# A fused FFN and autocorrelation kernel: flag sum on TensorE, output scaled on ScalarE, x added on GpSimd

**Trace summary.** How to read it: one execution, slowest core, us unless ns; L and a number is a source line. 1 busy time by engine, 2 the same in 40 slices (tenths; PEclk the granted TensorE clock), 3 DMA queues, 4 the chain that set the end, 5 groups by cost and what they waited for, 6 DMA issues and landing times.

```text
span 958.4 us, 11140 instructions
## 1 busy us (share of the span) xinstructions
PE 868.9 (91%) x4034; PEld 444.6 (46%) x4034; DVE 640.9 (67%) x1007; ACT 298.6 (31%) x441; POOL 301.3 (31%) x401
## 2 busy tenths in 40 slices
PE   3868857899899997999979998999979998999997
PEld 3323325644365434843446343844447443653465
DVE  7578834777675795578846786667846776653444
ACT  4653504133222333133232332223322331323221
POOL 6444443034321443034430453133430343300000
PEclk9789977999989997999989999999979999899999
DMA  9735102321034101321124110431023210140003
GB/s 313 202 114 146 28 0 50 111 88 34 28 82 167 34 28 44 116 89 34 28 51 160 38 36 26 124 124 34 28 50 110 89 34 7 43 161 1 1 1 132
DMA packets 53719, 71.53 MB, mean 75 GB/s; under 512 B 37152, under 2 KB 39424, under 8 KB 53392
## 3 DMA queue, kind: packets, MB, share of 16 engines
q1 hardware_dynamic: 53648, 70.69, 23.8%
HBM read 45.51 MB, written 16.78 MB: 65 GB/s over the span
## 4 chain that ended last, share of the span: by engine, by line
PE 58%; DVE 15%; issue 11%; DVEq 7%; SPq 3%; ACT 3%; POOL 3%; DMA 0%; ACTq 0%; POOLq 0%
PE g L1066 14%; PE u L1066 13%; PE zb L1142 4%; PE g L1166 4%; PE u L1166 4%; DVEq L741 4%; DVE junk L680 4%; DVE h L725 4%; PE u L1173 3%; PE g L1173 3%; PE g L1175 3%; PE u L1175 3%; PE g L1083 2%; ACT sil L510 2%; DVE acc L737 1%
## 5 line engine op out<-in xcount | busy, mean ns | idle before, releaser
L1066 PE MATMUL g<-xt,w_h 128*128 128x512 f16 x672 | 203.3, 384 | 10.1 <-DVE w_l L911 5.5
L510 ACT ACTIVATE sil<-g,winv 128x512 f32<-128x512 f32 (+1 forms) x176 | 120.1, 683 | 268.6 <-PE g L1083 224.7
L1066 PE MATMUL u<-xt,w_h 128*128 128x512 f16 x672 | 202.0, 383 | 0.0
L725 DVE SCALAR_TENSOR_TENSOR h<-u,winv,sil 128x512 f32<-128x512 f32 x168 | 125.7, 748 | 97.8 <-ACT sil L510 83.0
L680 DVE CUSTOM_DVE_ANT_0 junk<-xn,abc 128x1024 bf16<-128x1024 f32 x112 | 155.5, 1388 | 32.2 <-issue 28.6
L439 POOL TENSOR_TENSOR ve<-mv,three 128x1 f32<-128x1 f32 x32 | 6.8, 211 | 389.6 <-DVE mv L663 339.4
L1066 PE MATMUL g<-xt,w_l 128*128 128x512 f16 x336 | 128.7, 383 | 0.0
L1066 PE MATMUL u<-xt,w_l 128*128 128x512 f16 x336 | 128.1, 381 | 0.0
L1066 PEld LDWEIGHTS u<-xt,w_h 128*128 128x128 f16 x672 | 66.3, 99 | 81.0 <-issue 3.0
L1066 PEld LDWEIGHTS g<-xt,w_h 128*128 128x128 f16 x672 | 57.2, 98 | 97.7 <-issue 35.9
L1142 PE MATMUL zb<-h,a2st 128*6 128x512 f32 (+1 forms) x352 | 70.2, 639 | 35.5 <-DVE h L725 35.5
(11 more groups left out here) (163 smaller groups left out, 1184.7 us busy)
## 6 DMA issues: line engine op xcount, KB each, us to landing
xr<-in_x SPq DMA_DIRECT2D x34, 512.0 KB, 4.7
out_x<-ob SPq DMA_DIRECT2D x32, 512.0 KB, 2.9
xf<-in_x SPq DMA_DIRECT2D x30, 512.0 KB, 3.5
raw_w<-in_w2t SPq DMA_DIRECT2D x1, 2560.0 KB
raw_w<-in_w1t SPq DMA_DIRECT2D x3, 768.0 KB, 7.9
raw_w<-in_w3t SPq DMA_DIRECT2D x3, 768.0 KB, 9.5
abc<-in_a SPq DMA_DIRECT2D x1, 2048.0 KB, 14.0
xt<-hl SPq DMA_TRANSPOSE x32, 3.4
```

Of the source, the lines that this page charges most:

```text
L510: return nc.scalar.activation(out, in_, f, **kw)
L725: stt(out=h[0:n, p % NH, :], in0=up, scalar=winv[0:n, 2 * (p // 6) + 1:2 * (p // 6) + 2], in1=sil[0:n, p % 2, :], op0=ALU.mult, op1=ALU.mu ...
L1066: o = mm(bank[:], a, x, start=opens and t == 0, stop=closes and t == len(terms) - 1)
```

**Timings so far.**

- median of 3 runs: 961.63 us (959.44 to 963.8)
- profiled execution: its time / span: 960.48 us / 958.4 us
- TensorE busy: 868.9 us (91%)
- VectorE busy: 640.9 us (67%)
- ScalarE busy: 298.6 us (31%)
- GpSimd busy: 301.3 us (31%)
- mean granted TensorE clock: 0.949
- VectorE pass over an output tile, 128x1024: 1.29 us, two per tile
- ScalarE pass over 128x1024 (normalisation): 1.24 us
- GpSimd add of 128x512 (a half-width tile): 1.27 us
- TensorE, down phase of one output tile: 7.9 us (502.41 to 510.27)

**Computes.**

```python
xn = _layernorm(x, axis=-1)                      # x: (2, 2048, 1024) f32, 4096 tokens
f = rfft(xn); corr = irfft(f * conj(f))          # autocorrelation of each token's row
weights, delay = top_k(corr, 6)                  # s: sum of xn rolled by delay, weighted
s = sum(roll(xn, delay) * softmax(weights))      #    by the softmax of the six weights
def _qlora_linear(x, wq, A, B):
    return x @ tile(wq, (1, 4)).T + (x @ A.T @ B.T) * 0.5
g = silu(_qlora_linear(silu(_qlora_linear(xn, w1q, a1, b1)) * _qlora_linear(xn, w3q, a3, b3),
                       w2q, a2, b2))             # hidden size 2752
return x + s * g
```

**Change tried.** The sum over partitions leaves GpSimd: TensorE multiplies `rest` (now bf16) with a 128x128 tile of ones into one column of the PSUM bank `mb`, behind pair 18, and VectorE reads the flag there. The last tile's projections now stand ahead of the flag's reading, in both branches. ScalarE multiplies the gated rows by the row's scale; VectorE does one operation per output tile, and GpSimd adds x, behind its work for the next group. In group 0 the fourth normalisation of group 1 moves from behind pair 20 to behind the low-rank copies. TensorE's transposes of the projections wait for the flag's reading.

```diff
-        rest = sb("rest", [P, 1], F32)
-        rest_all = sb("rest_all", [P, 1], F32)
+        rest = sb("rest", [P, 1], BF16)
+        ones_h = sb("ones_h", [P, P], BF16)
...
-        C_AT, I_AT = (5, 9), (11, 15)
+        C_AT, I_AT, FLAG_AT = (5, 9), (11, 15), 18
...
 # gpsimd
                 for q in range(4):
                     if q == 3:
-                        pool.wait_ge(rest_done, i + 1)
-                        nc.gpsimd.partition_all_reduce(rest_all[:], rest[:], P, RADD).then_inc(rall_done, 1)
                         for n in range(HN if i == 0 else 0):
                             w2_low(n)
                     if i + 1 < NG:
                         spread(i + 1, q)
                         differences(i + 1, q)
                         sums(i + 1, q)
+                for q in range(4):
+                    pool.wait_ge(prod_done, at_tile(i, q))
+                    tt(ob[q % 2][:], ob[q % 2][:], xrs[q % 2][:], ALU.add).then_inc(final_done, 1)
...
 # scalar
             def tail_shifts(i):
                 act.wait_ge(mult_done, at_pair(i, LAST - 1))
                 if i:
-                    act.wait_ge(final_done, at_tile(i - 1, 3))
+                    act.wait_ge(prod_done, at_tile(i - 1, 3))
...
             def down(i, q):
                 if i or q:
-                    act.wait_ge(final_done, at_tile(i, q - 1))
+                    act.wait_ge(prod_done, at_tile(i, q - 1))
                 for half, bank in enumerate((gb[DN[q]], ub[DN[q]])):
                     act.wait_ge(dn_ready, at_tile(i, q, 2, half + 1))
                     A(gg[:, 512 * half:512 * half + 512], bank[:], ACT.Silu).then_inc(dn_read, 1)
+                act.wait_ge(dn_read, at_tile(i, q, 2, 2))
+                A(gg[:], gg[:], scale=c_rs[:, q:q + 1]).then_inc(scaled_done, 1)
...
-                    if not last and p in NORM_AT:
+                    if not last and p in NORM_AT[:3 if i == 0 else 4]:
                         normalise(i + 1, NORM_AT.index(p))
...
                 z2_copies(i)
+                if i == 0:
+                    normalise(1, 3)
...
 # vector
             def current(i):
                 dve.wait_ge(normed, at_tile(i, 3))
                 if i:
-                    dve.wait_ge(final_done, at_tile(i - 1, 3))
+                    dve.wait_ge(prod_done, at_tile(i - 1, 3))
+                    dve.wait_ge(scaled_done, at_tile(i - 1, 3))
...
+            def tile_ready(i, q):
                 dve.wait_ge(xr_loaded[q % 2], 16 * (2 * i + q // 2 + 2))
-                dve.wait_ge(dn_read, at_tile(i, q, 2, 2))
+                dve.wait_ge(scaled_done, at_tile(i, q))
                 if i or q >= 2:
                     dve.wait_ge(stored[q % 2], 16 * (2 * i + q // 2))
-                stt(out=o[:], in0=x[:], scalar=c_mean[:, q:q + 1], in1=gg[:], op0=ALU.subtract, op1=ALU.mult)
-                drain()
-
-            def add_input(i, q):
-                x, o = xrs[q % 2], ob[q % 2]
-                stt(out=o[:], in0=o[:], scalar=c_rs[:, q:q + 1], in1=x[:], op0=ALU.mult,
-                    op1=ALU.add).then_inc(final_done, 1)
+
+            def multiply(i, q):
+                tile_ready(i, q)
+                stt(out=ob[q % 2][:], in0=xrs[q % 2][:], scalar=c_mean[:, q:q + 1], in1=gg[:], op0=ALU.subtract,
+                    op1=ALU.mult).then_inc(prod_done, 1)
...
                 z2_stack(i)
+                if not last:
+                    last_projections(i + 1)
                 dve.wait_ge(rall_done, i + 1)
-                ts(some[:], rest_all[:], 0.0, None, ALU.is_gt)
+                ts(some[:], mb[:, 0:1], 0.0, None, ALU.is_gt).then_inc(flag_read, 1)
                 drain()
                 flag = dve.value_load(some[0:1, 0:1])
...
                 with dve.Else():
-                    if not last:
-                        last_projections(i + 1)
                     for q in range(4):
                         multiply(i, q)
-                        add_input(i, q)
                         if not last and q == 0:
                             z_split()
...
 # tensor
+            def flag_sum(i):
+                pe.wait_ge(rest_done, i + 1)
+                mm(mb[:, 0:1], ones_h[:], rest[:], start=True, stop=True).then_inc(rall_done, 1)
+
             def z_across(i):
                 pe.wait_ge(zs_done, i)
-                if i:
-                    pe.wait_ge(gap_done, at_group(i - 1, 2, 2))
+                pe.wait_ge(flag_read, i)
...
                     if p in I_AT:
                         lags(i, I_AT.index(p))
+                    if p == FLAG_AT:
+                        flag_sum(i)
```

More of the change, by code:

```diff
@@ L11 @@
 AX_X = mybir.AxisListType.X
-RADD = bass.bass_isa.ReduceOp.add
 P = 128
@@ L267, in build @@
         c_ready, sq_done, i_ready, gap_done = sem("c_ready"), sem("sq_done"), sem("i_ready"), sem("gap_done")
-        rest_done, rall_done = sem("rest_done"), sem("rall_done")
+        rest_done, rall_done, flag_read = sem("rest_done"), sem("rall_done"), sem("flag_read")
         g_ready, u_ready, sil_done, mult_done = sem("g_ready"), sem("u_ready"), sem("sil_done"), sem("mult_done")
@@ L273, in build @@
         zh2_done, z2_read = sem("zh2_done"), sem("z2_read")
+        scaled_done, prod_done = sem("scaled_done"), sem("prod_done")
         dn_ready, dn_read, final_done = sem("dn_ready"), sem("dn_read"), sem("final_done")
@@ L482, in _ @@
             nc.gpsimd.memset(ones[:], 1.0).then_inc(zeroed, 1)
-            pool.wait_ge(zeroed, 4)
+            nc.gpsimd.memset(ones_h[:], 1.0).then_inc(zeroed, 1)
+            pool.wait_ge(zeroed, 5)
             for q in range(4):
@@ L851, in aggregate @@
                     drain()
-            def multiply(i, q):
-                x, o = xrs[q % 2], ob[q % 2]
+            def tile_ready(i, q):
                 dve.wait_ge(xr_loaded[q % 2], 16 * (2 * i + q // 2 + 2))
-                dve.wait_ge(dn_read, at_tile(i, q, 2, 2))
+                dve.wait_ge(scaled_done, at_tile(i, q))
                 if i or q >= 2:
                     dve.wait_ge(stored[q % 2], 16 * (2 * i + q // 2))
-                stt(out=o[:], in0=x[:], scalar=c_mean[:, q:q + 1], in1=gg[:], op0=ALU.subtract, op1=ALU.mult)
-                drain()
-            def add_input(i, q):
-                x, o = xrs[q % 2], ob[q % 2]
-                stt(out=o[:], in0=o[:], scalar=c_rs[:, q:q + 1], in1=x[:], op0=ALU.mult,
-                    op1=ALU.add).then_inc(final_done, 1)
+            def multiply(i, q):
+                tile_ready(i, q)
+                stt(out=ob[q % 2][:], in0=xrs[q % 2][:], scalar=c_mean[:, q:q + 1], in1=gg[:], op0=ALU.subtract,
+                    op1=ALU.mult).then_inc(prod_done, 1)
             def general(i, q):
-                multiply(i, q)
+                tile_ready(i, q)
                 correlate(q, xrs[q % 2])
@@ L871, in general @@
                 aggregate(ob[q % 2])
-                tt(ob[q % 2][:], ob[q % 2][:], gg[:], ALU.mult)
-                drain()
-                add_input(i, q)
+                tt(ob[q % 2][:], ob[q % 2][:], gg[:], ALU.mult).then_inc(prod_done, 1)
             def w_tops(first, count):
@@ L999, in _ @@
             w_scale(2, 6)
-            dve.wait_ge(zeroed, 5)
+            dve.wait_ge(zeroed, 6)
             for i in range(NG):
@@ L1190, in _ @@
                         o.then_inc(x_ready, 1)
-            pe.wait_ge(zeroed, 4)
+            pe.wait_ge(zeroed, 5)
             def w_tops(first, count):
```

**Predicted.** TensorE sets the time, busy 868.9 of 958.4 us. Gains of 50 us in six groups and 4 in group 0: 961.6 - 54 + 5 + 2.5 = 915; predicted 917 us, 900 to 936.

**Effect.** The kernel now needs 5.1% less time.

The changed kernel takes 912.18 us (910.45 to 912.28, 4 runs) against 960.9 us before (959.44 to 963.8): a ratio of 0.9485, 95% interval 0.9459 to 0.9511, or 49 us less. The profiled execution has a span of 910.1 us (958.4 before) and a mean granted TensorE clock of 0.976 (0.949 before).

The account below looks back on a forecast made before the run.

Parts of the forecast that it names:

- The wait would go whole, 5.1 us in each of groups 1 to 6: End of the up phase: TensorE's wait for the last hidden product goes whole, 5.1 us a group.
- The clock would come back, worth about 3.4 us a group: TensorE's clock returns: 2.2 us lost over the 16 us of that stretch, another 1.2 us over the 29 behind.
- Group 0 would give 4 us: Group 0 gains some 4 us, as its last normalisation moves out of the gates' way.
- The flag pass would wait 0.6 us in TensorE's order, eight times, 5 us: Behind pair 18 in TensorE's order, the flag pass waits 0.6 us for its input, eight times, costing 5 us.
- The rest of the output's work would be hidden except behind the last tile: Output tiles: ScalarE pass of 1.24 and GpSimd add of about 2.54 us hidden under the down projection's 8 us a tile.
- The end would be 2.5 us longer: Behind the last tile, the output's ScalarE pass and GpSimd add are not hidden and cost 2.5 us.

**Why the prediction was right, and which two steps missed.**

The prediction was 917 us, 900 to 936, and 912 us was measured. The main cause of the measured outcome is that the partition reduction left GpSimd. It had held back GpSimd's next work, the scales of the next group's fourth tile; ScalarE, in program order, held the last gate behind that tile's normalisation, and TensorE stood still and then ran at its lower clock. With that reduction alone replaced by a one-column matmul of TensorE, and the rest of the change left out, the kernel took 907.2 us against 959.6. With all of the change kept and the reduction alone put back it took 954.2.

- **The wait would go whole, 5.1 us in each of groups 1 to 6.** Right: seven waits of 35.5 us for the last hidden product became one of 0.3 us, since the scales started 0.1 us behind the statistics instead of 5.6 to 6.0. It is the delay that counts: with chains of memsets in the reduction's place, scales later by 2.0, 4.4 and 6.7 us made TensorE wait 0.93, 3.3 and 5.6 us. With the reduction put back they were 5.8 us later, and TensorE waited 4.9.
- **The clock would come back, worth about 3.4 us a group.** Right in direction and near in size: it had been 0.86 and 0.96 over the 16 and 29 us at and behind the wait, and it is 1.00 over both. Per group 7.5 us were gained. With the 0.6 us of the new wait named below added and the 5.1 us of the old one taken off, 3.0 us came with the clock and what follows it.
- **Group 0 would give 4 us, because its last normalisation moves out of the gates' way.** It gave 5.7 us up to the projections' transposes, but the late normalisation is not needed for it, as either part alone gives as much: these transposes began at 177.4 us before, at 170.1 with the late normalisation and the reduction in place, at 171.2 with the reduction gone and the normalisation in its old place, and at 171.7 with both. The last three differ by no more than executions of kernels that are alike up to there, 169.9 to 172.2.
- **The flag pass would wait 0.6 us in TensorE's order, eight times, 5 us.** This step failed. The 0.6 us came from one group of the old trace, where VectorE's result was there 0.81 us behind the start of pair 18's last matmul; in groups 1 to 6 of the same trace it was 0.17 to 0.89 us behind, 0.2 in three of them, in the last group 2.3 us ahead, and in group 0 3.4 us behind. In the new trace the flag pass cost nothing that shows in groups 1 to 7: from the start of the matmul ahead of it to that of the next low-rank pass lay 0.31 to 0.39 us, and 0.31 to 0.32 before. Its only wait was one of 3.1 us in group 0. With the sum alone changed it waited three times, 5.6 us in all, 4.8 of them in group 0.
- **The rest of the output's work would be hidden except behind the last tile.** This failed too. TensorE's transposes of the projections now wait for VectorE, 0.5 to 0.7 us in each of groups 1 to 6, 3.6 us in all, and 4.7 in group 0, where it had been 2.8. The first cast of the projections' split lasts 2.4 us beside GpSimd's addition of x, in all seven groups, and 0.17 us without it. With the split moved ahead of the first product those six waits were gone and the kernel took 905.5 us, 6.7 less.
- **The end would be 2.5 us longer.** It is 2.2 us longer: ScalarE's pass of 1.15 and GpSimd's addition of 2.34 us stand where a VectorE pass of 1.28 us was.

That the sum came out so near is in part luck: in groups 1 to 6 the flag pass was given 3.6 us that did not come, and the transposes took 3.6 us that nothing had been put down for. The terms themselves add up to 915; nothing in the prediction says why it then gives 917.

The rearrangement of the output is worth nothing as built: VectorE's passes were not what TensorE waited for, and without the rearrangement the kernel is 3 to 5 us faster. With the split moved ahead of the first product it is no longer a loss that shows: 905.5 us against 907.2, with ratios to the kernel before of 0.9429 and 0.9451 and intervals that overlap.

**What to carry to other kernels.**

A wait is to be followed upstream until the engine that did nothing: here "TensorE waits for VectorE" led through the gate and the normalisation to GpSimd's "issue" around one tiny reduction. Price such an instruction by the stretch around it and by what stands behind it in that engine's order, and ask whether the array can do it in a column. Read a price in every group before multiplying it: here one group's row stood for eight, and four of them had shown less and one more. Move work between VectorE and GpSimd only when it is on the path, since the two can hold each other up.

**What the runs showed of the hardware.**

A partition reduction that is busy for 0.40 us kept GpSimd from its work for nearly 14 us: from 468.10, when its instruction ahead ended (the reduction's input was ready at 467.87), to 474.10, when the reduction began, and on from 474.50 to 481.88, when the next plain addition began. The source views of the two lines, the reduction's and that of the addition behind it, have configuration instructions for both, two for each of the eight reductions, and two for each of the six additions behind one beside two at the kernel's start:

```profile
L498 POOLq MODIFY_POOL_CONFIG  x16: 8/11/14, 120.2 to 824.2; - x16
L498 POOL PARTITION_ALL_REDUCE rest_all<-rest x8: 402/403/707, 125.9 to 906.7; - x8
L439 POOLq MODIFY_POOL_CONFIG  x14: 1/83/83, 1.0 to 805.8; - x14
```

In the kernel after, without the reduction, the addition's line has two of them, at 1.1 us, and no more:

```profile
L439 POOLq MODIFY_POOL_CONFIG  x2: 1/1/1, 1.1 to 1.2; - x2
```

The Trainium skill, page "GPSIMD Engine Reference", section 2.1 (Instruction dispatch), tells that a configuration instruction can bring new code into GpSimd's instruction memory and that the first call to freshly loaded code costs about 6 us more. The trace agrees ahead of the reduction (6.01 us of idle); it shows a second, longer stretch behind it, 7.38 us, before an ordinary addition. That the second is a load as well is likely from the configuration instructions on the addition's line, and was not isolated. In the last group the reduction's configuration had run at 824.2, long before its input was there; it then began at 906.67, 0.14 us behind that input (906.53). So in this one case the stretch ahead of the reduction was hidden, as GpSimd had nothing else to do.

VectorE's 16-element cast lasted 2.43 us beside a GpSimd addition of 2.41 us that had begun 0.01 us earlier. The Trainium skill, page "SBUF — State Buffer", section "Who interferes with whom", tells of a port pair that the two engines share, which the one that issues first holds for its whole instruction, and has a cast among the VectorE operations that can need it. The trace agrees, to the end of the addition: 480.51 and 480.54. It was so in all seven groups, with casts of 2.36 to 2.43 us; the same casts in the kernel before, and then in the kernel after, where the first of each pair meets the addition:

```profile
L690 DVE CAST zp<-zt x14: 174/175/175, 175.4 to 837.5; 128x16 bf16<-128x16 f32 x14
```

```profile
L697 DVE CAST zp<-zt x14: 174/1268/2432, 167.5 to 789.4; 128x16 bf16<-128x16 f32 x14
```

The small subtraction behind the cast, 0.18 us, never met an addition in the rows read here, so nothing is said of it.

TensorE's clock stayed at its upper level, 2.4 GHz, behind waits of 0.93 us in six groups. It fell to 1.2 GHz in five of six groups with waits of 3.3 us, and behind every wait of 4.5 us and more in groups 1 to 6. With the reduction put back a group took 6.9 us longer (110.2 - 103.3). The wait of 4.9 us replaced one of some 0.6 us for the transposes, a net 4.3 us, so the other 2.6 us came with the clock and what follows it.
